# A cross-attention prologue reordered: query weight rounded ahead of the first keys, products in that order, later heads of the first group stacked through DRAM

### What does this kernel compute?

```python
def attn(query, key, mask, ...):            # per batch: query = layernorm(x), key = value = ctx
    Q, K, V = (einsum('bsd,ed->bse', a, w) + b, split into 16 heads of 32)
    scores = einsum('bhqd,bhkd->bhqk', Q, K) / sqrt(32)
    scores = where(attn_mask, -1e9, scores)
    ctx = einsum('bhqk,bhkd->bhqd', softmax(scores, axis=-1), V)
    return einsum('bsd,ed->bse', ctx, o_w) + o_b

x = x + tanh(g_xattn) * attn(layernorm(x), ctx_1024, mask, ...)
x = x + tanh(g_ffn) * ffn(layernorm(x), ...)   # r = sigmoid(xr W_r), out = r * (relu(xk W_k)^2 W_v)
```

### What was edited?

The split of the query weight on DVE comes before the low part of the first keys, and PE makes two of the second keys' three products ahead of the first queries'. The identity is loaded ahead of the key weight and the context. The mask is widened and one row statistic of batch 1 is taken within the prologue, and the scaling of the output bias by the gate goes into group 1. The first half of the first values starts with the products that need no `wv_lo`. In group 0's stack, query heads 2 and 3 and key heads 1 to 3 come through DRAM (three loads of 2 or 3 heads each, per operand); the row copies of the rest start as soon as the rounded part is there. The second keys and queries are evicted one tile step earlier, and ACT's preparation of batch 1 is moved: its two first `xT_d` loads from group 0 to group 1.

```diff
@@ -78,8 +78,8 @@
     if nb == 1:
-        return {(0, 0, 0): ("xT", 0), (0, 0, 2): ("xT", 1), (0, 0, 12): ("store", 0), (0, 1, 0): ("spread", 0),
-                (0, 1, 14): ("xT", 2), (0, 2, 0): ("xT", 3)}
+        return {(0, 0, 14): ("store", 0), (0, 1, 0): ("spread", 0), (0, 1, 1): ("xT", 0), (0, 1, 2): ("xT", 1),
+                (0, 1, 15): ("xT", 2), (0, 2, 0): ("xT", 3)}
     return {(first, 3, 0): ("rows", 0), (first, 3, 2): ("rows", 1), (first, 3, 10): ("rows", 2),
@@ -87,14 +87,14 @@
-    return ((0, 0, 1), (0, 0, 3), (0, 0, 5), (0, 0, 7)) if nb == 1 else (
+    return (None, (0, 0, 3), (0, 0, 6), (0, 0, 9)) if nb == 1 else (
         (nb - 2, 3, 7), (nb - 2, 3, 9), (nb - 1, 0, 3), (nb - 1, 0, 5))
...
 PROLOGUE = C_ITEMS + T_ITEMS + [("K", 0), ("Q", 0), ("V", 0)]
-SECOND = {(0, 0, 1): "K", (0, 0, 3): "Q"}
+SECOND = {(0, 0, 0): "K", (0, 0, 2): "Q"}
 PE_SIDE_LAST = [PE_SIDE[0], PE_SIDE[1], parts("V", 3, *range(0, 6)), {}]
@@ -110,6 +110,7 @@
 DMA_HEAD = 16
+ROW_HEADS = (2, 1)
 BANDS = 3
@@ -250,7 +251,9 @@
         stacked = [sem(f"{n}_stacked") for n in "qk"]
-        copied = [[sem(f"{n}_copied_head{j}") for j in range(GH)] for n in "qk"]
+        copied = [[sem(f"{n}_copied_head{j}") for j in range(heads)] for n, heads in zip("qk", ROW_HEADS)]
+        first_st = [[sem(f"{n}_first_{part}_st") for part in ("hi", "lo")] for n in "qk"]
+        first_ld = [sem(f"{n}_first_ld") for n in "qk"]
         rows1_ld, rings_set, root_first = sem("rows1_ld"), sem("rings_set"), sem("root_first")
@@ -351,9 +354,9 @@
                 load_x(t)
+            sp.dma_start(ident[:], ident_d).then_inc(ident_ld, 16)
             load_w(1, wk)
             load_ctx(0)
-            sp.dma_start(ident[:], ident_d).then_inc(ident_ld, 16)
             for t, a in ((bq_col, bq), (bk_col, bk)):
@@ -374,14 +377,35 @@
             sp.dma_start(cT_raw[:], x[bass.ds(S, S), :].rearrange("(p t) c -> p t c", t=TT)).then_inc(rows1_ld, 16)
+            def store_first(which, part):
+
+                sp.dma_start(qk_dram[0, which, part], (qk_hi, qk_lo)[part][which][:].bitcast(F32)).then_inc(
+                    first_st[which][part], 16)
+
+            def load_first(which, part):
+
+                rows = ROW_HEADS[which]
+                sp.wait_ge(first_st[which][part], 16)
+                for band in range(BANDS):
+                    if ((0, 0, 1), (0, 1, 0))[which][band] == part:
+                        sp.dma_start(stack[0][which][HD * band:HD * (band + 1), rows:GH, :].bitcast(F32),
+                                     qk_dram[0, which, part].rearrange("(j d) t -> d j t", j=GH)[:, rows:GH, :]).then_inc(
+                                         first_ld[which], 16)
+
+            sp.wait_ge(side_hi, hi_no(None, ("K", 0)) + 1)
+            store_first(1, 0)
+            copy_rows(1, 0, (0, 2), qk_hi)
             sp.wait_ge(side_done, done(side_no(None, ("K", 0))))
-            for j in range(GH):
-                copy_rows(1, j, (0, 2), qk_hi)
-                copy_rows(1, j, (1,), qk_lo)
+            copy_rows(1, 0, (1,), qk_lo)
+            store_first(1, 1)
+            load_first(1, 0)
+            sp.wait_ge(side_hi, hi_no(None, ("Q", 0)) + 1)
+            store_first(0, 0)
             sp.wait_ge(side_done, done(side_no(None, ("Q", 0))))
-            for j in range(2, GH):
-                copy_rows(0, j, (0, 1), qk_hi)
-                copy_rows(0, j, (2,), qk_lo)
+            store_first(0, 1)
+            load_first(1, 1)
+            load_first(0, 0)
+            load_first(0, 1)
@@ -613,8 +637,8 @@
                 if g == 0 and i % TT == 0:
-                    for heads in copied:
-                        pe.wait_ge(heads[j], BANDS * 16)
+                    for which in range(2):
+                        pe.wait_ge(copied[which][j] if j < ROW_HEADS[which] else first_ld[which], BANDS * 16)
                 if g and i % TILES == 0:
@@ -655,6 +679,18 @@
+            def first_values(keys):
+
+                for act_part, w in ((act_hi, w1_hi), (act_lo, w1_hi), (act_hi, w1_lo)):
+                    if w is w1_lo:
+                        pe.wait_ge(w_lo_done, 3)
+                    for a in range(CH):
+                        mm = nc.tensor.matmul(first_v_bank[:, keys * UNIT:(keys + 1) * UNIT],
+                                              act_part[1][:, a, keys * P:(keys + 1) * P], w[2][:, a, 0:UNIT],
+                                              start=act_part is act_hi and w is w1_hi and a == 0,
+                                              stop=w is w1_lo and a == CH - 1)
+                return mm
+
             def chunk_rounded(a):
@@ -670,26 +706,27 @@
+            product(1, 1, second_bank[1], w1_hi, act_hi, start=True)
+            product(1, 1, second_bank[1], w1_lo, act_hi)
+
             pe.wait_ge(w_hi_done, 2)
...
             product(0, 0, q_first, w1_hi, act_lo)
-            product(1, 1, second_bank[1], w1_hi, act_hi, start=True)
-            product(1, 1, second_bank[1], w1_lo, act_hi)
             pe.wait_ge(w_lo_done, 2)
...
             product(1, 1, second_bank[1], w1_hi, act_lo, stop=True).then_inc(second_mm[1], 1)
-
             pe.wait_ge(side_done, done(side_no(None, ("K", 0))))
...
             product(0, 1, second_bank[0], w1_lo, act_hi, stop=True).then_inc(second_mm[0], 1)
-            pe.wait_ge(w_lo_done, 3)
-            side(None, "V", 0, 0, 2)
+
+            pe.wait_ge(w_hi_done, 3)
+            first_values(0)
             for i in range(AHEAD_S):
                 scores(0, 0, i)
-            side(None, "V", 0, 1, 2)
+            first_values(1).then_inc(side_mm, 1)
             scores(0, 0, AHEAD_S)
@@ -855,11 +892,15 @@
                     act.wait_ge(heads, BANDS * 16)
+                for stored in first_st[which]:
+                    act.wait_ge(stored, 16)
                 nc.scalar.activation(qk_hi[which][:], second_bank[which][:], ACT.Identity,
...
                 for band, source in enumerate((qk_hi, qk_hi, qk_lo)):
+                    if j == 0 and band == 2:
+                        act.wait_ge(side_done, done(side_no(None, ("Q", 0))))
                     act.dma_start(stack[0][0][HD * band:HD * (band + 1), j, :].bitcast(F32),
@@ -930,7 +971,7 @@
                 side(None, kind, n)
-            act.wait_ge(side_done, done(side_no(None, ("Q", 0))))
+            act.wait_ge(side_hi, hi_no(None, ("Q", 0)) + 1)
             for j in range(2):
@@ -1140,21 +1181,24 @@
                 side(None, "T", n)
+            split_w(0)
             side(None, "K", 0)
-            split_w(0)
+            dve.wait_ge(mask_ld, 16)
+            nc.vector.tensor_scalar(mask_big[:], mask_u8, MASKED, None, ALU.mult).then_inc(mask_done, 1)
             dve.wait_ge(consts, 1)
...
             split_w(2)
-            dve.wait_ge(mask_ld, 16)
-            nc.vector.tensor_scalar(mask_big[:], mask_u8, MASKED, None, ALU.mult).then_inc(mask_done, 1)
+            row_stats(1, 0)
             dve.wait_ge(mask_done, 1)
...
             mask_and_min(0, 0, 1)
+            mask_and_min(0, 0, 2)
             dve.wait_ge(bv_ld, 16)
             side(None, "V", 0)
-            mask_and_min(0, 0, 2)
-            dve.wait_ge(consts, 2)
-            nc.vector.tensor_scalar(tgbo[:], tgbo[:], tg[:, 0:1], None, ALU.mult).then_inc(consts, 1)
+
+            def gate_bias():
+                dve.wait_ge(consts, 2)
+                nc.vector.tensor_scalar(tgbo[:], tgbo[:], tg[:, 0:1], None, ALU.mult).then_inc(consts, 1)
@@ -1170,6 +1214,8 @@
                         tile_step(b, c, i)
+                        if (b, c, i) == (0, 1, 1):
+                            gate_bias()
                         if i == TILES - 2:
...
```

### What does the profiler show before the change?

The page is one execution under the profiler, slowest core; times in us unless marked ns, Lnnn a source line. Parts: engine busy times, 40 slices in busy tenths (PEclk is TensorE's granted clock), DMA queues, the critical chain, the costliest instruction groups (busy, mean ns, idle before and its releaser), DMA issues.

```text
span 1146.6 us, 21580 instructions
## 1 busy us (share of the span) xinstructions
PE 1117.5 (97%) x7216; PEld 897.7 (78%) x7216; DVE 868.7 (76%) x1964; ACT 684.6 (60%) x1527; POOL 366.3 (32%) x595
## 2 busy tenths in 40 slices
PE   5999999999999999999999999979999999999998
PEld 4778777778778778777877777857888888888887
DVE  6878887888788877887788778868666766666764
ACT  4767776777677777777778767755233322332232
POOL 0143144045036016215203501672443244323421
PEclk9999999999999999999999999989999999999999
DMA  8775675774775577457666457903221113111200
GB/s 271 201 199 148 179 212 140 194 198 134 193 202 151 161 201 208 131 168 217 160 186 194 139 151 204 263 21 102 72 94 56 56 56 109 57 55 55 75 19 37
DMA packets 95709, 162.48 MB, mean 142 GB/s; under 512 B 13296, under 2 KB 22640, under 8 KB 95472
## 3 DMA queue, kind: packets, MB, share of 16 engines
q1 hardware_dynamic: 84912, 143.37, 43.8%
q10 hardware_dynamic: 10688, 17.73, 5.4%
HBM read 109.91 MB, written 49.57 MB: 139 GB/s over the span
## 4 chain that ended last, share of the span: by engine, by line
PE 91%; DVE 2%; DMA 2%; POOL 1%; issue 1%; ACT 0%; SPq 0%; DVEq 0%; ACTq 0%; POOLq 0%
PE bank L562 30%; PE bank L631 18%; PE bank L593 14%; PE bank L622 10%; PE bank L643 9%; PE bank L601 8%; PE bank L756 1%; DMA w_raw<-wvvT 1%; DVE neg_s L1089 1%; DMA rden_dram<-ctx_sb 0%; POOL w2r_lo L1442 0%; POOL w2v_lo L1442 0%; PE bank L608 0%; PE bank L745 0%; DMA qk_dram<-k_lo 0%
## 5 line engine op out<-in xcount | busy, mean ns | idle before, releaser
L914 ACT ACTIVATE probs<-neg_s,negmax 128x512 f32<-128x512 f32 x512 | 367.9, 720 | 64.1 <-DVE negmax L1089 61.9
L1089 DVE CUSTOM_DVE_ANT_0 neg_s<-bank,mask_big 128x512 f32<-128x512 f32 x512 | 343.8, 679 | 9.6 <-DVE mask_big L1149 1.0
L631 PE MATMUL bank<-ident,probs 128*128 128x128 f32 x2048 | 308.0, 273 | 3.0 <-DVE pT L1095 3.0
L631 PEld LDWEIGHTS bank<-ident,probs 128*128 128x128 f32 x2048 | 248.4, 141 | 51.4 <-issue 6.3
L1095 DVE COPY pT<-bank 128x512 f32<-128x512 f32 x254 | 174.9, 688 | 110.3 <-PE bank L631 108.8
L622 PE MATMUL bank<-k_stack,q_stack 96*128 96x512 f32 x512 | 242.2, 474 | 0.0
L921 ACT COPY pT<-bank 128x512 f32<-128x512 f32 x258 | 149.7, 580 | 128.2 <-PE bank L631 127.4
L643 PE MATMUL bank<-pT,v_sb 128*32 128x512 f32 x1024 | 116.5, 595 | 0.6
L993 ACT ACTIVATE relu<-bank 128x512 f32<-128x512 f32 x32 | 19.1, 598 | 143.3 <-PE bank L562 141.3
L622 PEld LDWEIGHTS bank<-k_stack,q_stack 96*128 96x128 f32 x512 | 97.5, 190 | 1.1
L1429 POOL TENSOR_TENSOR o_sb<-o_sb,w_raw 128x1024 f32<-128x1024 f32 x15 | 36.6, 2442 | 189.6 <-DVE o_sb L1304 189.6
(11 more groups left out here) (158 smaller groups left out, 2140.8 us busy)
## 6 DMA issues: line engine op xcount, KB each, us to landing
k_stack<-qk_dram SPq DMA_DIRECT2D x93, 256.0 KB, 5.3
q_stack<-qk_dram SPq DMA_DIRECT2D x93, 256.0 KB, 5.8
cT_raw<-ctxT SPq DMA_DIRECT2D x8, 1024.0 KB, 7.9
rden_bc<-rden_dram SPq DMA_DIRECT2D x128, 64.0 KB, 6.0
ctx_dram<-ctx_sb SPq DMA_DIRECT2D x32, 256.0 KB, 2.2
c_raw<-ctx_dram SPq DMA_DIRECT2D x16, 512.0 KB, 4.1
x_in<-x SPq DMA_DIRECT2D x16, 512.0 KB, 5.0
qk_dram<-k_hi SPq DMA_DIRECT2D x31, 256.0 KB, 2.7
```

The lines of the kernel that those rows point to most:

```text
L631: mm = nc.tensor.transpose(pt_bank[i % 2][:, a * P:(a + 1) * P], probs[:, i % P_RING, a * P:(a + 1) * P], ident[:])
L914: nc.scalar.activation(probs[:, i % P_RING, :], neg_s[:, i % SM_RING, :], ACT.Exp, bias=negmax[:, k:k + 1], scale=-1.0, accum_out=den[:, g ...
L1089: nc.vector.tensor_tensor_reduce(neg_s[:, i % SM_RING, :], s_bank[tile_no(b, c, i) % S_BANKS][:], mask_big[:, q, :], 1.0, 3e38, ALU.add, A ...
```

### How fast was the old version?

| | |
|---|---|
| median of 3 runs | 1149.13 us (1148.04 to 1149.97) |
| profiled execution: its time, its span | 1148.36 us, 1146.6 us |
| PE busy over the span | 1117.5 us (97%) |
| DVE, ACT, POOL busy | 868.7, 684.6, 366.3 us |
| chain that ended last: PE, DVE, DMA | 91%, 2%, 2% |
| granted PE clock, mean | 0.996 |

### What was expected?

PE carries the chain nearly everywhere, but DVE bounds the prologue and group 0. First minimum 2.3 us plus group 0's 0.9 give 3.2, so 1149.13 - 3.2 = 1145.9 us, range 1144.0 to 1148.4.

### What happened to the run time?

The edit hardly moved the run time (-0.4%).

| | before | changed |
|---|---|---|
| median of 7 runs each, same chip | 1148.92 us (1147.91 to 1150.12) | 1143.98 us (1142.92 to 1146.37) |
| profiled execution: time, span | 1148.36, 1146.6 us | 1145.97, 1144.1 us |

The ratio is 0.996, with a 95% interval of 0.9949 to 0.9972: the kernel is 3.2 to 5.9 us faster. The profiled execution of the changed kernel took 2.0 us more than its median, so the two traces are 2.5 us apart where the medians are 4.9.

The account below looks back on a forecast made before the run.

Parts of the forecast that it names:

- Query weight first: Prologue on DVE: the query weight's low part, put ahead of the first keys, runs from about 19.7 us, 2.1 us earlier.
- First minimum at 29.0: End of the prologue: DVE's first minimum on a score tile starts at about 29.0 us instead of 31.32, a 2.3 us lead.
- The feared delay of key head 1: Group 0, fifth score tile: key head 1 through DRAM lands at about 32 us; a 1 us delay there is hidden.
- DVE relief worth 0.9: Group 0: DVE loses bias scaling (0.48 us) and one statistic (0.69); of this 1.17 us about 0.9 should show.

### Why was the prediction right in direction, and which of its terms were off?

The prediction said 1145.9 us, 3.2 faster, and 1144.0 to 1148.4 as the range. The kernel took 1143.98 against 1148.92 (ratio 0.996, interval 0.9949 to 0.9972), 0.02 us under the lower end. A second measurement gave 1144.86 against 1148.35, inside the range. The forecast was made of two terms, 2.3 us at the first minimum (DVE's first pass over a score tile) and 0.9 in group 0. The traces show 1.45 (1.65 counted from the landing of the context) and 1.27, together 2.72 instead of 3.2: the first term was too large and the second too small, and that their sum came out so close is luck.

**Main cause.** The kernel is faster because its start is shorter, in two places. The first queries are rounded 2.4 us sooner after the context lands (9.71 instead of 12.11 us from the first rounding of the context to that of the queries), and group 0's stretch from its first minimum to its first value product takes 23.71 us instead of 24.98. Of these 3.7 us, 0.75 are lost between the two. The first part needs both the early identity and the query weight's early split; the second is DVE work moved out of group 0: with it put back, the stretch was 24.88 us again. PE is busy nearly without a gap afterwards, so a lead of 2.72 us at that product was still 2.5 at the end of the trace.

**Query weight first: right, and only together with the identity.** The forecast was that the low query weight would run 2.1 us earlier and take the first queries with it. It ran from 19.61 instead of 21.81, 2.2 earlier, and the queries came 2.2 earlier. Counted from the context, the old order of split and products put back alone cost the queries 1.3 of the 2.4 us, and the kernel took 1146.38; the identity loaded late alone cost them 2.1, and it took 1147.08. The two losses exceed the gain when added: each part needs the other. The prediction had named the identity as what keeps PE from being the brake, without pricing it.

**First minimum at 29.0: wrong, it was 29.87.** The step put down no cost for DMA traffic around the row copies of the first query head. In the changed kernel the copy of its last band landed in 3.9 us, before in 2.1, and PE stood still for 1.02 us. With all heads filled by row copies and nothing through DRAM, the copy landed in 2.1 us again and the first minimum followed the queries by 5.34 us instead of 6.62. So the loads and stores through DRAM ate about 1 us of the lead. They need not: in the one trace of the kernel with the DVE work put back this copy was issued 0.4 us ahead of the first loads from DRAM and not 0.4 us behind them, it landed in 2.1 us (3.7 to 4.5 in the four traces in which it went out behind them), and the minimum followed the queries by 5.34 us with everything else through DRAM as in the changed kernel. The Trainium skill says, in "DMA: Bandwidth & Descriptors", section "Issuing engines are not separate DMA queues", that transfers started by different engines run on the same 16 DMA engines and interleave. The trace agrees: the late copies came from ACT's queue, the traffic from SP's.

**The feared delay of key head 1: absent from the changed kernel's traces, real in another, and hidden as forecast.** Key head 1 was to be in place at about 32 us, just when the fifth score tile wants it. Its last load landed at 32.1 and the tile's scores started at 32.53; PE shows no wait for a key stack in either trace of the changed kernel, which had already lost 1.0 and 0.8 us on the query copy. In the kernel with the DVE work put back the first scores came in time, and PE then stood still for 1.48 us in front of the fifth tile until about the landing of that load (31.7). The stretch was longer by the DVE work alone, so the wait was hidden behind DVE, as the prediction had said of one of 1 us.

**DVE relief worth 0.9: undersized, and for an incomplete reason.** The stretch shrank by 1.27 us. With the 1.17 us of work back in group 0 it was 24.88 us, 1.17 longer (DVE busy 23.11 us of it instead of 22.01), and the kernel took 1145.69. But the same relief given to the kernel before alone showed no gain (1148.58 against 1148.35, where 1.4 us faster to 0.7 slower cannot be told apart). In its trace PE ran into a new wait of 1.00 us for group 1's query stack, whose loads went out at 46.89 us; in the changed kernel they go out at 41.39. The prediction read group 0 as limited by DVE alone. A second limit lay close behind, and the change moved that one too. It did so, as far as the dates tell, by rounding the second operands a tile step earlier and by starting earlier; that step alone was not tried, nor was the move of the `xT_d` loads.

**What stays open.** The traces show 2.5 us, the medians 4.9 and 3.5. Both profiled executions of the changed kernel took more than its median (by 2.0 and 1.4 us), while that of the kernel before took no more than its own. Counted from the landing of the context the traces are 2.9 and 3.1 us apart at the first value product. The rest of the medians' difference, 0.4 to 2.0 us, was seen in no trace. One cost of the change may come and go: in an execution of the kernel with the old order that took 1150.4 us, PE waited 2.1 us in all for POOL's work on batch 1, whose `xT_d` loads the change had moved to group 1. Neither trace of the changed kernel has this wait.

### What carries over to other kernels?

Where a start-up chain crosses engines, price the whole set of moves: an earlier split on DVE paid only because PE's own late input was moved too. When one limit of a stretch is relieved, look at the date of the next transfer the stretch ends on; relief without an earlier issue of that transfer showed no gain here. And before replacing many small copies by fewer transfers through DRAM, look at what still lands in the same microseconds and at what is issued first: here one critical copy went from 2.1 to 3.9 us when it was issued 0.4 us behind the loads, and stayed at 2.1 when it was 0.4 us ahead of them.

### What did the runs show of the hardware?

The landing of the same loads at the start varied by more than the effects under study: the context was there at 12.34 us in one trace and at 13.99 in another, in kernels with the same order of those loads. Dates from two traces are therefore compared from that landing on.

What PE's clock costs after a pause also differs from trace to trace. From 752 to 759 us on PE stands still for 7.1 to 8.4 us in every trace. Windows of the trace of the kernel with the identity loaded late (busy us by engine, then granted clock, DMA share, GB/s):

```profile
757.50:760.00 2.50, 0.00 (x0) 0.00 (x0) 0.00 (x0) 0.00 (x0) 1.76 (x10) 0.62 0.00 0
760.00:762.50 2.50, 0.58 (x3) 0.61 (x4) 2.07 (x2) 0.00 (x0) 2.27 (x4) 0.50 0.00 0
762.50:765.00 2.50, 2.50 (x13) 2.32 (x12) 2.50 (x7) 1.17 (x3) 2.50 (x3) 0.51 0.00 0
765.00:767.50 2.50, 2.50 (x16) 1.93 (x15) 1.67 (x6) 2.50 (x8) 1.82 (x2) 1.00 0.00 0
```

The clock was back at 1.00 (2.4 GHz) by 765 us, 3.1 us after PE took up work at 761.92. In the kernel before PE took up work at 763.71, and the clock was still at 0.50 (1.2 GHz) up to 767.5 us, 3.8 us later, though PE was busy all the time:

```profile
765.00:767.50 2.50, 2.50 (x14) 2.32 (x12) 1.81 (x6) 1.89 (x5) 2.50 (x3) 0.50 0.00 0
767.50:770.00 2.50, 2.50 (x13) 1.95 (x12) 1.59 (x4) 2.31 (x7) 1.09 (x1) 0.74 0.00 0
```

From the end of that pause to the last value product of attention the kernel with the late identity took 15.13 us and the kernel before 15.90, and the other traces lay between 15.13 and 16.25.
